# Transformer block with routed experts: shared expert in transposed form ahead of the routed tiles, weight loads and pieces rescheduled

**Profiler page.** One profiled execution on the slowest core, in us unless ns is written; L12 is line 12 of the kernel. 1 busy time (PEld: TensorE's weight loads), 2 busy tenths in 40 slices (PEclk: granted clock), 3 DMA queues, 4 the chain that ended last, 5 costly groups with the idle time before them and its releaser, 6 DMA issues.

```text
span 289.3 us, 5529 instructions
## 1 busy us (share of the span) xinstructions
PE 226.9 (78%) x1709; PEld 187.0 (65%) x1709; DVE 195.9 (68%) x566; ACT 123.7 (43%) x288; POOL 72.3 (25%) x90
## 2 busy tenths in 40 slices
PE   5988685959877979597869439868979999999600
PEld 2552463848756867386647229757969999999600
DVE  6664858576777896678645267969766777775366
ACT  4344621424653455254525334473442555555300
POOL 6021110001110120231032100535211445444572
PEclk9599998699999999599979656997995999999955
DMA  6999714962873017224223111342361144420093
GB/s 180 366 337 333 207 57 113 266 234 80 247 208 93 0 44 203 84 75 105 78 27 103 54 50 50 88 138 51 102 159 52 55 129 118 127 77 34 3 315 121
DMA packets 29974, 37.33 MB, mean 129 GB/s; under 512 B 4068, under 2 KB 24805, under 8 KB 29947
## 3 DMA queue, kind: packets, MB, share of 16 engines
q1 hardware_dynamic: 24234, 28.89, 34.4%
q0 software_dynamic: 1872, 4.23, 4.2%
q10 hardware_dynamic: 3840, 3.86, 4.1%
HBM read 16.60 MB, written 14.86 MB: 109 GB/s over the span
## 4 chain that ended last, share of the span: by engine, by line
PE 44%; DVE 24%; DMA 10%; issue 8%; SPq 5%; ACT 4%; POOL 3%; POOLq 0%; ACTq 0%; DVEq 0%
PE ST L1057 9%; PE A L1057 5%; PE Y L1057 4%; DVE rowmax L861 3%; SPq L427 3%; PE TB L1057 3%; PE Y L1110 3%; PE SQ L1096 2%; DMA rows<-in_wqkv 2%; DMA arena_hi<-m_lo 2%; PE ST L1077 2%; PE SQ L1235 2%; PE ST L1026 2%; PE BB L1057 2%; DVE st L713 2%
## 5 line engine op out<-in xcount | busy, mean ns | idle before, releaser
L592 ACT ACTIVATE PR<-ST 128x384 f32<-128x384 f32 x64 | 30.8, 490 | 30.9 <-PE ST L1077 30.3
L861 DVE TENSOR_REDUCE rowmax<-SQ 128x2 f32<-128x256 f32 (+1 forms) x64 | 34.4, 551 | 13.4 <-PE SQ L1096 13.2
L1096 PE MATMUL SQ<-arena_lo,arena_hi 126*128 126x256 f32 (+1 forms) x128 | 30.2, 323 | 0.0
L545 POOL DMA_INDIRECT ys<-V,target x23 | 22.4, 973 | 27.2 <-DVE target L1009 23.3
L1077 PE MATMUL ST<-arena_hi,arena_lo 128*128 128x256 f32 (+1 forms) x128 | 28.9, 309 | 0.0
L508 POOL DMA_INDIRECT xs<-rows,slot x16 | 16.6, 1037 | 36.2 <-DVE slot L828 32.6
L1092 PE MATMUL SQ<-mask_b,ident_b 128*128 128x256 bf16 x64 | 19.1, 298 | 6.1 <-DVE rowmax L861 4.2
L671 ACT ACTIVATE ra<-ST 128x176 f32<-128x176 f32 x39 | 12.4, 318 | 25.6 <-PE ST L1057 25.5
L520 POOL TENSOR_TENSOR ra<-ra,rb 128x256 f32<-128x256 f32 x8 | 7.8, 969 | 59.1 <-DVE rb L906 59.1
L1077 PEld LDWEIGHTS ST<-arena_hi,arena_lo 128*128 128x128 f32 x128 | 21.3, 209 | 1.2
L1096 PEld LDWEIGHTS SQ<-arena_lo,arena_hi 126*128 126x128 f32 x128 | 21.7, 212 | 0.0
(11 more groups left out here) (239 smaller groups left out, 665.4 us busy)
## 6 DMA issues: line engine op xcount, KB each, us to landing
wstage<-in_w SPq DMA_DIRECT2D x14, 352.0 KB
xs<-gb_bc SPq DMA_DIRECT2D x9, 520.0 KB, 9.2
xs<-gb_bc ACTq DMA_DIRECT2D x7, 520.0 KB, 4.1
PR<-xs SPq DMA_DIRECT2D x19, 130.0 KB, 2.1
arena_hi<-qk_hi SPq DMA_DIRECT2D x16, 128.0 KB, 2.8
arena_lo<-qk_hi SPq DMA_DIRECT2D x16, 128.0 KB, 2.7
spread<-mods SPq DMA_DIRECT2D x4, 384.0 KB, 3.7
wstage<-in_wmod SPq DMA_DIRECT2D x1, 1024.0 KB, 6.7
```

The source lines that it names most:

```text
L545: G.indirect_dma_start(out=ys[:, :], out_offset=bass.IndirectOffsetOnAxis(ap=target[:, j % XR:j % XR + 1], axis=0), in_=yrow[:, j % YR, :] ...
L592: nc.scalar.activation(PR[:, n % PSLOTS, :], ST[n % 2][:, 0:3 * P], ACT.Exp, scale=D ** -0.5)\
L861: VE.tensor_reduce(rowmax[:, t, col:col + 2], src, AX.X, ALU.max).then_inc(S["sq_free"], 1)
L1096: last = M(bk[:, e, 0:(t + 1) * P], unit(0, b, c)[0:Q_ROWS, at + t * P:at + (t + 1) * P], unit(1, b, c)[0:Q_ROWS, at:at + (t + 1) * P], st ...
```

**Timings so far.**

| what | value |
|---|---|
| time, median of 3 runs | 289.53 us (289.15 to 291.55) |
| the profiled execution's own time | 291.1 us |
| its span, of which the profile tells | 289.3 us |
| TensorE matmul busy | 226.9 us, 78% |
| VectorE busy | 195.9 us, 68% |
| ScalarE busy | 123.7 us, 43% |
| GpSimd busy | 72.3 us, 25% |
| chain that ended last, by engine | PE 44%, DVE 24%, DMA 10%, issue 8%, SyncE queue 5%, ACT 4%, POOL 3% |

**Reference program.**

```python
sa, ca, ga, sb, cb, gb = (mod[:, 0], mod[:, 1], mod[:, 2], mod[:, 3], mod[:, 4], mod[:, 5])
h = _layernorm(x, axis=-1) * (1 + ca) + sa
x = x + ga * _L0_attn_ref(h, L0_attn_w_atten, L0_attn_w_proj)
h = _layernorm(x, axis=-1) * (1 + cb) + sb
x = x + gb * _L0_ffn_ref(h, ...)

# _L0_ffn_ref, xf = h as 1024 x 256
probs = jax.nn.softmax(xf @ gate_w.T / TEMP, axis=-1)
topk_vals, topk_idx = jax.lax.top_k(probs, TOPK)
h = jax.nn.silu(jnp.einsum('nd,ehd->neh', xf, w1)) * jnp.einsum('nd,ehd->neh', xf, w3)
expert_out = jnp.einsum('neh,edh->ned', h, w2)
y = jnp.einsum('ned,ne->nd', expert_out, expert_mask)
hs = jax.nn.silu(xf @ sw1.T) * (xf @ sw3.T)
y = y + hs @ sw2.T
```

**Patch.** The shared expert's up products are computed transposed: the weights are the stationary operand and the 256 tokens of a batch the moving one, so that the hidden values come out with the hidden channels on the partitions, and no turn of them is needed ahead of the down product. It runs as 12 units (4 batches x 3 chunks of 128, 128 and 96 hidden channels), each of two groups of six products up and two of three down, all with 256 columns. All twelve stand ahead of the routed tiles, at steps 64 to 72 and 77 to 79; the first routed tile stays at step 82. The up products of the units use the SQ banks and their down products BB; the gate's product moves from BB to A. The five late w13 parts are cast at steps 50 to 62 and the four w2 parts at steps 64 to 70, the low parts of the latter by GpSimd. The back pieces of batches 1 to 3 stand at other steps.

```diff
-BACK_LAST = {"y_out0": 10, "y_out1": 18, "spread": 18, "y_turn0": 19, "n_turn0": 19, "y_turn1": 21, "proj0": 21,
-             "n_turn1": 21, "proj1": 22, "stats": 22, "norm": 23, "h2_turn": 24, "gate": 25, "g_turn": 26,
-             "route": 26, "rank": 27, "send0": 27, "send1": 29, "send2": 28, "send3": 28}
+BACK_SECOND = {**BACK_AT, "rank": 40, "send0": 41, "send1": 42, "send2": 43, "send3": 43}
+BACK_THIRD = {**BACK_AT, "n_turn1": 26, "proj1": 28, "stats": 29, "norm": 30, "h2_turn": 33, "gate": 34, "g_turn": 35,
+              "route": 35, "rank": 37, "send0": 39, "send1": 39, "send2": 41, "send3": 41}
+BACK_LAST = {"y_out0": 10, "y_out1": 18, "spread": 18, "y_turn0": 19, "n_turn0": 20, "y_turn1": 21, "proj0": 21,
+             "n_turn1": 22, "proj1": 23, "stats": 23, "norm": 24, "h2_turn": 26, "gate": 27, "g_turn": 28,
+             "route": 28, "rank": 30, "send0": 30, "send1": 30, "send2": 31, "send3": 31}
...
-JOBS = STEPS * B + 4
+JOBS = STEPS * B
...
 PARTS_W = [("w13", slot, None) for slot in range(W13_EARLY)] + \
-          [("w2s", k, range(EXPERTS, WAYS)) for k in range(2)] + \
+          [("w2s", 0, None)] + \
           [("w13", slot, None) for slot in range(W13_EARLY, WAYS)] + \
           [("w2", k, range(q, q + 4)) for k in range(2) for q in range(0, EXPERTS, 4)]
-EARLY_W = W13_EARLY + 2
+EARLY_W = W13_EARLY + 1
+LATE_W = EARLY_W + WAYS - W13_EARLY
...
-NJOBS = NTILES * SHARED + ETILES
-LATE = 1
-def shared_half(n):
+CHUNKS = [(0, P), (P, P), (2 * P, SHARED * HIDDEN - 2 * P)]
+SH = len(CHUNKS)
+EARLY_B = 4
+EARLY_SHARED = EARLY_B * SH
+NJOBS = B * SH + ETILES
+EXPERTS_AT = JOBS + 18
+def shared_unit(n):
     late = n - ETILES
-    return n if n < (NTILES - LATE) * SHARED else late if late >= (NTILES - LATE) * SHARED else None
+    return n if n < EARLY_SHARED else late if late >= EARLY_SHARED else None
 def expert_tile(n):
-    return n - (NTILES - LATE) * SHARED if shared_half(n) is None else None
-LAST = JOBS + NJOBS + 3
+    return n - EARLY_SHARED if shared_unit(n) is None else None
+def job_step(n):
+    if n < EARLY_SHARED:
+        return JOBS + n + (4 if n >= 3 * SH else 0)
+    return EXPERTS_AT + n - EARLY_SHARED
+LAST = job_step(NJOBS - 1) + 4
...
-    return -5 + 8 * n if n < EARLY_W else STEPS * B + 1 + 2 * (n - EARLY_W)
+    if n < EARLY_W:
+        return -5 + 8 * n
+    return STEPS * 3 + 2 + 3 * (n - EARLY_W) if n < LATE_W else STEPS * B + 2 * (n - LATE_W)
...
-                          ("back", [BACK_AT] * (B - 1) + [BACK_LAST])):
+                          ("back", [BACK_AT, BACK_SECOND, BACK_THIRD, BACK_LAST])):
...
-A_TURN = turns("qkv0", "qkv1", "proj0", "proj1")
-B_TURN = turns("qkv0", "qkv1", "gate")
...
+A_TURN = turns("qkv0", "qkv1", "proj0", "proj1", "gate")
+B_TURN = turns("qkv0", "qkv1")
...
                 return w13[:, at], wstage[:, n % 2, 0:W13_COLS], [w[:, at] for w in arena_p]
+            if what == "w2s":
+                cols = SH * C
+                return w2s, wstage[:, n % 2, 0:cols], [w[:, :, :].rearrange("p k n -> p (k n)") for w in w2s_p]
             cols = len(ways) * C
-            lo = (ways[0] - (EXPERTS if what == "w2s" else 0)) * C
-            src = w2[:, k, ways[0] * C:ways[0] * C + cols]
-            home = {"w2s": w2s_p, "w2": w2_v}[what]
-            return src, wstage[0:HALF, n % 2, 0:cols], [w[:, k, lo:lo + cols] for w in home]
+            lo = ways[0] * C
+            return w2[:, k, lo:lo + cols], wstage[0:HALF, n % 2, 0:cols], [w[:, k, lo:lo + cols] for w in w2_v]
+        def up_bank(n):
+            unit_n = shared_unit(n)
+            return SQ[n % 2] if unit_n is not None and unit_n < EARLY_SHARED else ST[n % 2]
+        def turned(n):
+            return sum(expert_tile(k) is not None for k in range(n + 1))
         def jobs_at(step, lag):
-            n = step - JOBS - lag
-            return [n] if 0 <= n < NJOBS else []
-        NS = (NTILES - LATE) * SHARED
+            return [n for n in range(NJOBS) if job_step(n) + lag == step]
+        def parts_ready(engine, count):
+            engine.wait_ge(S["part_ready"], min(count, LATE_W))
+            if count > LATE_W:
+                engine.wait_ge(S["late_ready"], count - LATE_W)
...
+                    if name == "part" and b >= LATE_W:
+                        pool.wait_ge(S["part_hi"], b + 1)
+                        _, raw, (hi, lo) = part_views(b)
+                        G.tensor_tensor(lo, raw, hi.bitcast(F32), ALU.subtract).then_inc(S["late_ready"], 1)
...
-                        i, half = divmod(shared_half(n), SHARED)
-                        if half == SHARED - 1:
-                            pool.wait_ge(S["shared_out"], i + 1)
-                            G.tensor_tensor(x_sb[:, i, :], x_sb[:, i, :], shared_y[:, i % 2, :], ALU.add)\
-                             .then_inc(S["shared_added"], 1)
+                        b, chunk = divmod(shared_unit(n), SH)
+                        if chunk == SH - 1:
+                            pool.wait_ge(S["shared_out"], b + 1)
+                            mine = x_sb[:, TILES * b:TILES * (b + 1), :]
+                            G.tensor_tensor(mine, mine, shared_y, ALU.add).then_inc(S["shared_added"], 1)
                         continue
...
                     if name == "gate":
-                        act.wait_ge(S["b_full"], B_TURN[key] + 1)
-                        nc.scalar.copy(g8[:, :], BB[0:EXPERTS, 0:T]).then_inc(S["b_free"], 1)
+                        act.wait_ge(S["a_full"], A_TURN[key] + 1)
+                        nc.scalar.copy(g8[:, :], A[0:EXPERTS, 0:T]).then_inc(S["a_free"], 1)
...
                         if b == EARLY_W:
+                            act.wait_ge(S["st_full"], (B - 1) * HEADS)
+                        if b == LATE_W:
                             act.wait_ge(S["st_full"], B * HEADS)
...
-                    nc.scalar.activation(gated[:, n % 2, :], ST[n % 2][:, 0:HIDDEN], ACT.Silu).then_inc(S["gated_ready"], 1)
+                    if expert_tile(n) is None:
+                        size = CHUNKS[shared_unit(n) % SH][1]
+                        nc.scalar.activation(gated[0:size, n % 2, :], up_bank(n)[0:size, 0:T], ACT.Silu)\
+                          .then_inc(S["gated_ready"], 1)
+                    else:
+                        nc.scalar.activation(gated[:, n % 2, 0:HIDDEN], ST[n % 2][:, 0:HIDDEN], ACT.Silu)\
+                          .then_inc(S["gated_ready"], 1)
                 for n in jobs_at(step, 1):
-                    act.wait_ge(S["w_full"], n + 1)
                     if n >= 2:
                         act.wait_ge(S["down_full"], n - 1)
+                    if expert_tile(n) is None:
+                        size = CHUNKS[shared_unit(n) % SH][1]
+                        act.wait_ge(S["hid_ready"], n + 1)
+                        nc.scalar.copy(hid_s[0][0:size, n % 2, :], hid[0:size, n % 2, :]).then_inc(S["hid_hi"], 1)
+                        continue
+                    act.wait_ge(S["w_full"], turned(n))
                     nc.scalar.copy(hid_p[0][:, n % 2, :, :], SQ[n % 2][0:HALF, 0:2 * P].rearrange("p (k q) -> p k q", k=2))\
...
-                    if name == "part":
+                    if name == "part" and b < LATE_W:
                         dve.wait_ge(S["part_hi"], b + 1)
                         _, raw, (hi, lo) = part_views(b)
                         low(lo, raw, hi).then_inc(S["part_ready"], 1)
...
                 for n in jobs_at(step, 0):
                     j = expert_tile(n)
                     dve.wait_ge(S["gated_ready"], n + 1)
-                    if n >= 2:
-                        dve.wait_ge(S["w_full"], n - 1)
-                    up = ST[n % 2][:, HIDDEN:2 * HIDDEN]
+                    if n >= 2 and expert_tile(n - 2) is None:
+                        dve.wait_ge(S["hid_split"], n - 1)
+                    elif n >= 2:
+                        dve.wait_ge(S["w_full"], turned(n - 2))
                     if j is None:
-                        VE.tensor_tensor(hid[:, n % 2, :], gated[:, n % 2, :], up, ALU.mult).then_inc(S["hid_ready"], 1)
+                        size = CHUNKS[shared_unit(n) % SH][1]
+                        VE.tensor_tensor(hid[0:size, n % 2, :], gated[0:size, n % 2, :], up_bank(n)[0:size, T:2 * T],
+                                         ALU.mult).then_inc(S["hid_ready"], 1)
                     else:
                         dve.wait_ge(S["row_known"], j + 1)
-                        VE.scalar_tensor_tensor(hid[:, n % 2, :], gated[:, n % 2, :], prob[:, j % XR:j % XR + 1], up,
-                                                ALU.mult, ALU.mult).then_inc(S["hid_ready"], 1)
+                        VE.scalar_tensor_tensor(hid[:, n % 2, 0:HIDDEN], gated[:, n % 2, 0:HIDDEN], prob[:, j % XR:j % XR + 1],
+                                                ST[n % 2][:, HIDDEN:2 * HIDDEN], ALU.mult, ALU.mult)\
+                          .then_inc(S["hid_ready"], 1)
                 for n in jobs_at(step, 1):
```

(172 more changed lines are left out.)

**Predicted.** The prediction took TensorE to bound the kernel once routed tiles flow, but not just before, where the change acts. From 289.5 us it took 8.3 and 1.7 us and added 0.5 us: 280.0 us, range 275.5 to 285.5 us.

**Effect.** Run time went up by 1.9%.

The changed kernel took 295.26 us (median of 4 runs, 294.53 to 297.0) against 290.54 us for the kernel before on the same chip: ratio 1.0188, interval 1.013 to 1.0245. It is slower, where 280.0 us was forecast; whether by 2% or more, the interval leaves open.

What follows compares the result with a forecast made beforehand.

Steps and rivals of the forecast that it cites:

- 0.5 us for a delay of the last batch's routing: Before the routed tiles: interleaved products and GpSimd subtractions can delay the last routing, taken as 0.5 us added.
- its slower case: Larger in-order TensorE units and slow GpSimd subtractions delay last batch's statistics and scatters over 10 us; about 292 us; slower 0.04.
- The shared units mostly fill time in which TensorE was idle: Ahead of the last batch's projection: four more units mostly fill idle time, TensorE being busy 5.22 of 10 us, 160-170 us.
- TensorE's shared work falls by over 1 us: Shared expert on TensorE: from over 27 us in 16 halves with transposes to 25.6 us in 12 units.
- The wait for weights goes, and the first routed down product comes 8.3 us earlier: Between last routed rows and first down product: early w2 parts and no backlog bring it from 223.84 to about 215.5 us.
- 1.7 us at the end, from two late shared products less: Ahead of the last routed down product: two late up products of 0.97 us leave, saving 1.7 us after exposed latency.

**Why the prediction was wrong.**

**The main cause.** The change put the four subtractions that make the low parts of w2, on GpSimd at steps 64 to 70, three of them beside the last batch's attention output and projection. With them cut to 64 of 1024 columns (the low parts of the other columns are left out) and all else kept, the kernel took 287.87 us instead of 295.26 us. That is 7.4 us, more than the whole loss of 4.7 us, and 1.05% (interval 0.35% to 1.74%) faster than the kernel before. The last scatter of token rows, which every routed tile waits for, is issued at 202.79 us before, 213.79 us after and 206.68 us with this cut.

**How it acts.** In the changed kernel a VectorE subtraction of two SBUF tiles that takes 0.42 us alone took 2.06, 1.89 and 1.91 us beside GpSimd's subtractions of 2.3 to 2.4 us, and ended 0.27 to 0.29 us after them each time. These holds add up to 4.6 us on a chain where VectorE's results (the normalised attention, the projection's residual, the statistics) come one after the other, and TensorE waited with it, 2.56 and 2.11 us for VectorE's results behind two of them. From the last batch's first normalised tile to its statistics TensorE's granted clock was 0.83, and 1.00 with the cut; twelve shared products on the path took 2.86 and 2.35 us there, and 1.49 us with the cut. That fits the difference between 4.6 and the 7.1 us that the scatter gained, but no run shows it apart from the holds. The Trainium skill, page "SBUF — State Buffer", section "SBUF: two separate sides", says that VectorE and GpSimd share a port pair under an exclusive lock, held for the whole instruction, and that a VectorE operation with two SBUF inputs meets it only against a GpSimd operation that reads SBUF. The ends of the four held operations agree with it (the fourth beside an addition of GpSimd to `x_sb`, 1.67 us), and so do two operations with an input in PSUM, which took 0.42 us inside a GpSimd operation. The recorded start of the fourth doesn't tell who came first: 198.27 us, against 198.35 us for GpSimd, which held it. The transposed form is what made the hidden values an SBUF operand: before, the turn left them in PSUM.

**It isn't GpSimd alone.** With VectorE making those low parts at the same steps, the kernel took 292.7 us. That is only 2.6 us better, 1.4 us when each is taken against the runs of the kernel before that were taken beside it: VectorE then has 1.22 us of work at each place, and the last scatter is issued at 210.31 us. Before the change VectorE made the w2 parts from 199.71 us on, behind that batch's routing, and only the last of the four (214.09 us) stands on the chain of waits. How the 7.4 us divides between the choice of engine and the place isn't settled by the times, since the intervals of the two kernels (1.013 to 1.0245 and 1.0039 to 1.0193) overlap. GpSimd's subtractions at their old place behind the routing were not run. What is shown is that this work at these steps is the largest single share of the loss that any run took away.

Step by step:

- **0.5 us for a delay of the last batch's routing: this step failed.** It was 11.0 us at the last scatter. The prediction named both ways to a delay, products in TensorE's order and GpSimd's slow subtractions, put them at over 10 us in its slower case (about 292 us), and then gave a slower kernel a chance of 0.04. The 0.5 us was worked out from no row: it didn't ask which VectorE operations would run beside GpSimd's, nor count that the low parts of w2, on whichever engine, moved from behind the routing to ahead of it.
- **The shared units mostly fill time in which TensorE was idle: half right.** From 160 to 170 us TensorE's busy time rose from 5.22 to 7.46 us and its clock from 0.58 to 0.83. But from the last batch's first tile to its statistics TensorE had 134 products instead of 64, and the shared ones stand for 10.4 us on the chain of waits there. With a single pass in the shared units the kernel took 293.33 us, 2 us less; with units and pieces back at their old steps 292.28 us, 3 us less. These are real but smaller shares, and they don't add to the first: single pass and cut subtractions together took 287.34 us. That TensorE's shared work falls by over 1 us did not show either: its matmuls were busy 226.9 us before and 227.2 us after, at mean granted clocks of 0.885 and 0.888.
- **The wait for weights goes, and the first routed down product comes 8.3 us earlier: right in kind, half in size.** No weight load stands between scatter and product any more, and the distance from the last scatter to the first down product fell from 21.05 to 16.45 us, 4.6 us. The forecast needed 215.5 - 202.8 = 12.7 us. 2.4 us of the rest is an order: the last shared down product stood behind the turn of the first routed rows in TensorE's list, so it waited for rows that it doesn't need, and the next turn waited for its result. One step later for the routed tiles brought the distance to 14.0 us and the time to 293.6 us. The remaining 1.3 us look like a cold start, which no run tested: TensorE sat 4.81 us without work before the first rows, and from 216.4 to 230.2 us its granted clock was 0.63.
- **1.7 us at the end, from two late shared products less: it came to 0.4 us.** From the first down product to the first read of ys it took 51.40 us before and 281.21 - 230.24 = 50.97 us after. The last tiles came faster, and the last copy then waited 1.5 us for one of the three output buffers, whose scatter took 3.88 us to land.

The sum on the traces: 11.0 - 4.6 - 0.4 = 6.0 us, against 5.9 us between the two spans.

**What to carry to other kernels.**

Before giving work to an idle engine, list what runs beside it: a long GpSimd operation on SBUF next to VectorE operations with two SBUF inputs can cost more than VectorE would have needed for it, and a form that moves an operand from PSUM to SBUF opens this door. Price work by the chain it lands next to, not by the engine's busy share; work taken from behind a batch's routing and put ahead of it delays everything that waits for the routing. When filling idle time on an in-order engine, put nothing that is ready behind something that waits for a transfer.

**What the hardware showed beyond the expected.**

Taking products away from TensorE gave little back, and its clock fell with them. With half of its products gone between the last batch's first tile and its statistics (67 for 134) the stretch fell only from 20.3 to 17.5 us, and the granted clock from 0.83 to 0.61; VectorE's busy time stayed at 14.4 us and its holds stayed too, so how much of this is the clock remains open. Taking the holds away from VectorE did the reverse: the clock rose from 0.83 to 1.00, and with 4.6 us of holds gone the last scatter came 7.1 us earlier.

The rows also fit a hold the other way, seen once in this trace: GpSimd's first subtraction was recorded at 163.77 us, 0.08 us after VectorE had begun a subtraction of two SBUF tiles of 0.88 us; it took 3.02 us, where the other three took 2.34 to 2.41 us.
